# One-hots to VectorE, reciprocals to ScalarE: a graph attention layer on one core

## The chip, the core and the metric

The kernel runs on one core of a Trainium2 chip. The core has TensorE (PE, matrix products, with its weight loads shown as PEld), VectorE (DVE), ScalarE (ACT), GpSimd (POOL) and SyncE (SP), which issues most DMAs. Each has its own queue of instructions, worked off in order, and they meet by semaphores. The metric is device time in microseconds (us), of which lower is better: three timed runs, and one more execution that is profiled.

## The reference

A graph layer over 50,000 nodes of 128 features and 50,000 edges. Edges are sorted by destination in the inputs; the sums go by `src`, which is random.

```python
h = jnp.maximum(_layernorm(x, axis=-1), 0.0)
q = (h[src] @ qW).reshape(-1, 4, 32)
k = (h[dst] @ kW).reshape(-1, 4, 32)
v = (h[dst] @ vW).reshape(-1, 4, 32)
expAtt = jnp.exp(jnp.clip(jnp.einsum('ehd,ehd->eh', q, k), -10.0, 10.0))
attNorm = jax.ops.segment_sum(expAtt, src, num_segments=n_nodes)[src]
att = expAtt / (attNorm + 1e-08)
res = (att[:, :, None] * v).reshape(-1, 128)
x = x + jax.ops.segment_sum(res, src, num_segments=n_nodes)
```

## The kernel before

**First stage** (`sort_*`, 49 groups g of 1024 nodes and 1024 edges). It does two things side by side. One: the edges are sorted into 512 buckets of 98 source nodes. VectorE makes one-hots of the buckets (`e_hot`), GpSimd scales them (`e_unit`), TensorE counts with them into `p_rank`, VectorE reads the count (`e_count`, L592), makes the rank and the place matrices (`e_one`, `e_put`, L606, L611), and TensorE adds each edge's payload to a table (`p_tab`, L726). Two: each node is normalised (statistics on VectorE, L635, moments on GpSimd, `n_ln` and `n_rstd` on ScalarE, L676 and L679, eight `n_h` on ScalarE, L670), turned by TensorE (`p_hT`, L737), copied with Relu by ScalarE (`n_hT`, L654), and projected (`p_q`, L749) in two halves. ScalarE copies the first half out of PSUM (`n_q`, L659), VectorE the second (`keep`, L618). `h` goes to `h_rows`, `q` to `q_rows` in DRAM. The groups are cut in three spans (16, 16 and 17), and at each border a table is read out.

**Between the stages** VectorE squeezes the table rows of the first of four fields to the 128 edge slots of each bucket: 16 rounds of a `max` of eight and a `match_replace` that deletes them (L799, L801). TensorE turns the slots, VectorE unpacks them into columns (`dst_col`, `place_col`, function `columns`).

**Second stage** (`attend_*`, 256 steps k, two buckets each). The stages of a step, one pair after the other:
- ScalarE copies the indices (`a_idx`, L990, six steps ahead), GpSimd gathers 2x128 rows of `h` (`a_h`, L868), SyncE loads `q` and `x` and stores the result.
- ScalarE makes the one-hots of the edges' places, four steps ahead: `a_off` = |place - column| in two halves (L980), `a_hot` = relu(1 - `a_off`) (L984).
- TensorE turns `a_h` and `a_hot` three steps ahead (L1031, L1034), ScalarE copies both with Relu (`a_T`, L974), and TensorE makes each edge's q (L1023, copied as `a_qe`) and its k and v (`p_kv`, L1040) two steps ahead.
- VectorE multiplies q and k (`a_prod`, L905), sums per head (`a_att`, L916) and clips (`a_clip`, L924); ScalarE takes the exponential (L962); VectorE multiplies with v (`a_res`, L935); TensorE sums per node with the one-hot (`p_sum`, L1013, shown as p_q) in the next step.
- VectorE adds 1e-8 to that sum's denominators (`a_den`, L921), takes the reciprocal (`a_inv`, L927), multiplies (`a_mean`, L929) and adds x one step later (`a_out`, L913).

The other three fields are squeezed in the second stage, by VectorE: `squeeze` puts half a round behind each step of the loops that `SQUEEZE = (1, 5, 9, 13)` bounds, in units of eight steps, that is behind steps 8 to 103. The order on each engine is written out by hand: `step(m, b)` gives what the engine does for k = 8m + b, and `later(m, b, n, DEEP)` is the pair n steps ahead. Buffers are eight deep (`DEEP`), or two. `p_sum` is one bank.

## Time and profile before

| | us |
|---|---|
| median of three runs | 1043.9 (1040.98 to 1046.61) |
| the profiled execution | 1050.22 |
| its span | 1048.5 |
| TensorE busy | 871.4 (83%) |
| VectorE busy | 912.5 (87%) |
| ScalarE busy | 804.9 (77%) |
| GpSimd busy | 687.2 (66%) |

Busy time is summed over the whole span, and what a change is worth is read from the stretch where it acts. The first stage ends near 324 us, the squeeze between the stages near 346, and the first `a_prod` of the second stage starts at 361.59. In a row, "idle" is the time in which the engine did nothing just before the instruction, and the name behind it is what ended that time.

### The profile page before, as it was taken

How to read it: one execution, taken by the hardware profiler on the slowest of the kernel's cores; microseconds unless marked ns; L12 is line 12 of the kernel's file. 1: busy time of each engine (PE TensorE's matmuls, PEld its weight loads, DVE VectorE, ACT ScalarE, POOL GpSimd, SP SyncE). 2: the span in 40 equal slices, each digit the busy share in tenths (PEclk: the TensorE clock that was granted, in tenths of full speed). 3: DMA queues.
4: the chain of work that ended last, by engine and by line, in shares of the span. 5: the costliest groups of instructions: out<-in, count | busy, mean ns of one | idle time of the engine just before them, and what ended most of it. 6: DMA issues, size and time to landing. Idle time of an engine off the chain costs nothing.

```text
span 1048.5 us, 26883 instructions
## 1 busy us (share of the span) xinstructions
PE 871.4 (83%) x6056; PEld 736.4 (70%) x6056; DVE 912.5 (87%) x3133; ACT 804.9 (77%) x2447; POOL 687.2 (66%) x967
## 2 busy tenths in 40 slices
PE   3888888788885488889888988999989898899886
PEld 1566666666664377777777777888878787788875
DVE  8898999999997389999999999888878888888887
ACT  2788887888887377877787877888878887788884
POOL 4665666665651476777776776777767777677773
PEclk9999999999998599999999999999999999999999
DMA  3577777777763356666665666666655666566663
GB/s 107 195 260 249 244 251 252 257 264 241 246 252 138 93 154 157 165 161 158 160 162 155 163 162 158 169 163 170 166 149 164 166 164 169 160 165 166 165 170 89
DMA packets 199431, 188.66 MB, mean 180 GB/s; under 512 B 21529, under 2 KB 172433, under 8 KB 199375
## 3 DMA queue, kind: packets, MB, share of 16 engines
q1 hardware_dynamic: 182991, 154.43, 47.6%
q0 software_dynamic: 16384, 33.59, 13.6%
q8 instruction: 23, 0.38, 0.1%
q14 instruction: 33, 0.27, 0.1%
HBM read 111.04 MB, written 76.89 MB: 179 GB/s over the span
## 4 chain that ended last, share of the span: by engine, by line
issue 38%; PE 27%; POOL 18%; DMA 6%; DVE 5%; ACT 5%; POOLq 1%; ACTq 0%; DVEq 0%
POOL a_h L868 18%; PE p_q L749 9%; PE p_rank L705 8%; DMA a_h<-h_rows,a_idx 6%; PE p_hT L737 4%; ACT n_q L659 3%; PE p_tab L726 2%; PE p_tab L1031 1%; ACT a_off L980 1%; DVE t_left L801 1%; DVE t_slots L799 1%; PE p_rank L1040 1%; PE p_q L1013 1%; PE p_tab L1040 1%; PE p_tab L1034 1%
## 5 line engine op out<-in xcount | busy, mean ns | idle before, releaser
L868 POOL DMA_INDIRECT a_h<-h_rows,a_idx x512 | 492.8, 963 | 215.3 <-issue 165.5
L974 ACT ACTIVATE a_T<-p_tab 128x512 f32<-128x512 f32 x256 | 152.6, 596 | 97.8 <-PE p_tab L1034 89.3
L1031 PE MATMUL p_tab<-ident,a_h 128*128 128x128 f32 x512 | 105.9, 289 | 75.3 <-DMA a_h<-h_rows,a_idx 71.3
L1013 PE MATMUL p_q<-a_res,a_hot 128*98 128x132 f32 x1024 | 159.0, 278 | 7.8 <-DVE a_res L935 5.3
L1013 PEld LDWEIGHTS p_q<-a_res,a_hot 128*98 128x98 f32 x1024 | 140.1, 165 | 34.1 <-DVE a_mean L929 9.9
L749 PE MATMUL p_q<-q_w,n_hT 128*128 128x128 f32 (+1 forms) x784 | 110.6, 285 | 63.5 <-ACT n_q L659 57.5
L980 ACT ACTIVATE a_off<-iota_f,place_col 128x98 f32<-128x98 f32 x512 | 161.8, 367 | 0.0
L670 ACT ACTIVATE n_h<-n_x,n_bias,n_rstd 128x128 f32<-128x128 f32 (+1 forms) x392 | 160.4, 485 | 0.3 <-POOL n_bias L572 0.3
L749 PEld LDWEIGHTS p_q<-q_w,n_hT 128*128 128x128 f32 (+1 forms) x784 | 100.0, 193 | 83.1 <-ACT n_q L659 69.2
L1023 PE MATMUL p_hT<-a_q,a_T 98*128 98x128 f32 x1024 | 157.6, 276 | 0.7 <-ACT a_T L974 0.7
L1023 PEld LDWEIGHTS p_hT<-a_q,a_T 98*128 98x128 f32 x1024 | 136.6, 193 | 1.6 <-ACT a_T L974 1.1
L1040 PE MATMUL p_rank<-kv_w,a_T 128*128 128x256 f32 x512 | 132.6, 382 | 0.0
L1040 PE MATMUL p_tab<-kv_w,a_T 128*128 128x256 f32 x512 | 132.5, 382 | 0.0
L1031 PEld LDWEIGHTS p_tab<-ident,a_h 128*128 128x128 f32 x512 | 53.9, 142 | 107.9 <-issue 89.1
L984 ACT ACTIVATE a_hot<-a_off,one_col 128x196 f32<-128x196 f32 x256 | 117.2, 458 | 8.8
L548 POOL TENSOR_TENSOR e_unit<-e_hot,unit_b 128x1024 bf16<-128x1024 bf16 x49 | 93.3, 1905 | 42.2 <-DVE e_hot L586 35.5
L929 DVE TENSOR_TENSOR a_mean<-p_q,a_inv 98x256 f32<-98x256 f32 x256 | 108.6, 424 | 9.0
L913 DVE TENSOR_TENSOR a_out<-a_mean,a_x 98x256 f32<-98x256 f32 x256 | 107.0, 418 | 0.1
L916 DVE TENSOR_REDUCE a_att<-a_prod 128x8 f32<-128x256 f32 x256 | 105.3, 411 | 0.1
L921 DVE TENSOR_SCALAR a_den<-p_q 98x8 f32<-98x8 f32 x256 | 41.5, 162 | 72.2 <-PE p_q L1013 64.2
L654 ACT ACTIVATE n_hT<-p_hT 128x512 f32<-128x512 f32 (+1 forms) x98 | 58.3, 595 | 55.1 <-PE p_hT L737 54.8
L1034 PE MATMUL p_tab<-ident,a_hot 128*98 128x128 f32 x512 | 98.5, 274 | 0.1
(118 smaller groups left out, 1632.6 us busy)
## 6 DMA issues: line engine op xcount, KB each, us to landing
a_q<-q_rows SPq DMA_DIRECT2D x256, 98.0 KB
a_x<-in_x SPq DMA_DIRECT2D x255, 98.0 KB
out<-a_out SPq DMA_DIRECT2D x255, 98.0 KB
n_x<-in_x SPq DMA_DIRECT2D x48, 512.0 KB, 4.2
h_rows<-n_h SPq DMA_DIRECT2D x48, 512.0 KB, 5.1
q_rows<-n_q SPq DMA_DIRECT2D x48, 512.0 KB, 5.7
a_h<-h_rows,a_idx POOLq DMA_INDIRECT x512
n_x<-in_x SPq DMA_DIRECT2D x1, 424.0 KB
```

The costliest lines, as they stand in the source:

```text
L670: act.activation(n_h[0:parts1, b1, j, :], n_x[0:parts1, b1, j, :], ACT.Identity, bias=n_bias[0:parts1, b1, j:j + 1], scale=n_rstd[0:parts1 ...
L749: last = pe.matmul(p_q[0:parts, i * D:(i + 1) * D], n_hT[:, s, i * parts:(i + 1) * parts], q_w[:], start=True, stop=True)
L868: pool.indirect_dma_start(a_h[:, b, j, :], None, h_dram, bass.IndirectOffsetOnAxis(ap=a_idx[:, b, j:j + 1], axis=0)).then_inc(sa_h[b], 16)
L929: dve.tensor_tensor(a_mean[:, cp].rearrange("p j (h d) -> p j h d", h=HEADS), p_prev[:, :, 0:D].rearrange("p j (h d) -> p j h d", h=HEADS) ...
L974: act.activation(a_T[:, bh % 2].rearrange("p a b -> p (a b)"), p_aT[bh % 2][:], ACT.Relu).then_inc(sa_Tc, 1)
L980: act.activation(a_off[:, bh % 2, j, :], iota_f[:], ACT.Abs, scale=-1.0, bias=place_col[:, bass.ds(2 * kh + j, 1)]).then_inc(sa_off, 1)
L984: act.activation(a_hot[:, bh].rearrange("p a b -> p (a b)"), a_off[:, bh % 2].rearrange("p a b -> p (a b)"), ACT.Relu, scale=-1.0, bias=on ...
L1013: last = pe.matmul(p_sum[0:BUCKET, j * W:(j + 1) * W], a_hot[:, bp, j, :], a_res[:, c, j, :], start=True, stop=True)
L1023: last = pe.matmul(p_qe[:, j * D:(j + 1) * D], a_T[0:BUCKET, c, 2 + j, :], a_q[:, bq, j, :], start=True, stop=True)
L1031: pe.transpose(p_aT[bh % 2][:, j * 128:(j + 1) * 128], a_h[:, bh, j, :], ident[:])
L1034: last = pe.transpose(p_aT[bh % 2][0:BUCKET, (2 + j) * 128:(3 + j) * 128], a_hot[:, bh, j, :], ident[:])
L1040: last = pe.matmul(p_kv[bq % 4][:, j * 2 * D:(j + 1) * 2 * D], a_T[:, bq % 2, j, :], kv_w[:], start=True, stop=True)
```

## The change

In the first stage VectorE's copy `keep` of group g-3 moves from behind the count to behind the statistics, and ScalarE normalises six blocks before the second turning copy and two after, where it was four and four. In the second stage the one-hot is one comparison on VectorE, the denominators are inverted on ScalarE as exp(-ln(s + 1e-8)), the indices are copied eight steps ahead, and the squeezes are spread: eight rounds of the second field stand ahead of the first step, the others take two of each four steps up to step 167.

```diff
-    SQUEEZE = (1, 5, 9, 13)
+    EARLY = 8
+    SQUEEZE = (1, 5, 13, 21)
+    AHEAD = 8
...
                     count(g)
-                if dense(g - 3):
-                    keep(g - 3)
-                if ranked:
                     rank(g)
...
                     last.then_inc(sn_stats, 1)
+                if dense(g - 3):
+                    keep(g - 3)
                 if ranked:
                     put(g)
...
-                    norm(0)
+                    norm(0, 6)
...
-                    norm(1)
+                    norm(6, EG)
...
-                if b % 2 == 0:
+                if b % 4 == 0:
                     dve.max(t_top[:], t_row[:, f]).then_inc(st_top, 1)
-                else:
+                elif b % 4 == 1:
                     dve.match_replace(t_row[:, f], t_top[:], t_row[:, f], 0.0).then_inc(st_left, 1)
...
+            def squeeze_early():
+
+                for r in range(EARLY):
+                    dve.max(t_slots[:, 1, 8 * r:8 * r + 8], t_row[:, 1]).then_inc(st_top, 1)
+                    dve.wait_ge(st_top, ROUNDS + r + 1)
+                    dve.match_replace(t_row[:, 1], t_slots[:, 1, 8 * r:8 * r + 8], t_row[:, 1], 0.0).then_inc(st_left, 1)
+                    dve.wait_ge(st_left, ROUNDS + r + 1)
...
-                if before_:
-                    dve.wait_ge(sa_sum, kp + 1)
-                    dve.tensor_scalar(a_den[:, cp], p_prev[:, :, D:W], NORM_EPS, None, ALU.add).then_inc(sa_den, 1)
                 if now:
                     dve.wait_ge(sa_att, k + 1)
                     dve.tensor_scalar(a_clip[:, c], a_att[:, c], -CLIP, CLIP, ALU.max, ALU.min).then_inc(sa_clip, 1)
+                mh, bh, kh = later(m, b, 4, DEEP)
+                if there(kh, NP):
+                    need(dve, sa_sum, kh - DEEP + 1)
+                    dve.tensor_tensor(a_hot[:, bh], iota_f[:].unsqueeze(1).to_broadcast([SLOTS, 2, BUCKET]),
+                                      place_col[:, bass.ds(2 * kh, 2)].unsqueeze(2).to_broadcast([SLOTS, 2, BUCKET]),
+                                      ALU.is_equal).then_inc(sa_hot, 1)
                 if before_:
-                    dve.wait_ge(sa_den, kp + 1)
-                    dve.reciprocal(a_inv[:, cp], a_den[:, cp]).then_inc(sa_inv, 1)
                     dve.wait_ge(sa_inv, kp + 1)
...
             columns(0)
-            for k in range(DEEP):
-                step(0, k)
+            squeeze_early()
+            for k in range(-4, DEEP):
+                step(k // DEEP, k % DEEP)
...
                     act.activation(a_res[:, b % 2, :, D:W], a_clip[:, b % 2], ACT.Exp).then_inc(sa_exp, 1)
+                mp, bp, kp = later(m, b, -1, DEEP)
+                if there(kp, NP):
+                    act.wait_ge(sa_sum, kp + 1)
+                    act.activation(a_ln[:, bp % 2], p_sum[0:BUCKET, 0:2 * W].rearrange("p (j w) -> p j w", j=2)[:, :, D:W],
+                                   ACT.Ln, bias=least_col[:]).then_inc(sa_ln, 1)
+                    act.wait_ge(sa_ln, kp + 1)
+                    act.activation(a_inv[:, bp % 2], a_ln[:, bp % 2], ACT.Exp, scale=-1.0).then_inc(sa_inv, 1)
...
-                mh, bh, kh = later(m, b, 4, DEEP)
-                if there(kh, NP):
-                    need(act, sa_hot, kh - 1)
-                    for j in range(2):
-                        act.activation(a_off[:, bh % 2, j, :], iota_f[:], ACT.Abs, scale=-1.0,
-                                       bias=place_col[:, bass.ds(2 * kh + j, 1)]).then_inc(sa_off, 1)
-                    need(act, sa_sum, kh - DEEP + 1)
-                    act.wait_ge(sa_off, 2 * kh + 2)
-                    act.activation(a_hot[:, bh].rearrange("p a b -> p (a b)"),
-                                   a_off[:, bh % 2].rearrange("p a b -> p (a b)"), ACT.Relu, scale=-1.0,
-                                   bias=one_col[:]).then_inc(sa_hot, 1)
-                mi, bi, ki = later(m, b, 6, DEEP)
+                mi, bi, ki = later(m, b, AHEAD, DEEP)
```

VectorE in the second stage's loop, one step of the squeeze region, before:

```order
L913 TENSOR_TENSOR a_out<-a_mean,a_x 98x256
L916 TENSOR_REDUCE a_att<-a_prod 128x8
L921 TENSOR_SCALAR a_den<-p_q 98x8
L924 TENSOR_SCALAR a_clip<-a_att 128x8
L927 RECIPROCAL a_inv<-a_den 98x8
L929 TENSOR_TENSOR a_mean<-p_q,a_inv 98x256
L935 TENSOR_TENSOR a_res<-p_tab,a_res 128x2x128
L890 MAX t_top<-t_all 128x8
L903 REGISTER_ALU
L905 TENSOR_TENSOR a_prod<-p_tab,a_qe 128x256
```

And the same engine and place now, in a step without a squeeze (L487 and the ISA row belong to the one-hot's wait for a free buffer):

```order
L921 TENSOR_TENSOR a_out<-a_mean,a_x 98x256
L924 TENSOR_REDUCE a_att<-a_prod 128x8
L929 TENSOR_SCALAR a_clip<-a_att 128x8
L487 REGISTER_ALU
L933 ISA
L933 TENSOR_TENSOR a_hot<-iota_f,place_col 128x196
L938 TENSOR_TENSOR a_mean<-p_q,a_inv 98x256
L944 TENSOR_TENSOR a_res<-p_tab,a_res 128x2x128
L913 TENSOR_TENSOR a_prod<-p_tab,a_qe 128x256
```

`a_den` and the reciprocal are gone, and the one-hot stands between the clip and `a_mean`, which now waits for ScalarE.

ScalarE in the same loop, one step, before (`a_res` is the exponential of the attention):

```order
L962 ACTIVATE a_res<-a_clip 128x2x4
L967 ACTIVATE a_qe<-p_hT 128x256
L974 ACTIVATE a_T<-p_tab 128x512
L980 REGISTER_ALU
L980 ACTIVATE a_off<-iota_f,place_col 128x98
L980 ISA
L980 ACTIVATE a_off<-iota_f,place_col 128x98
L983 REGISTER_ALU
L984 ACTIVATE a_hot<-a_off,one_col 128x196
```

And now:

```order
L972 ACTIVATE a_res<-a_clip 128x2x4
L976 ACTIVATE a_ln<-p_q,least_col 98x8
L979 ACTIVATE a_inv<-a_ln 98x8
L984 ACTIVATE a_qe<-p_hT 128x256
L989 REGISTER_ALU
L991 ACTIVATE a_T<-p_tab 128x512
L487 REGISTER_ALU
L996 ISA
L996 ACTIVATE a_idx<-dst_col 128x2
```

The logarithm and its exponential stand directly behind the exponential of the attention, ahead of the copies; the three one-hot instructions are gone.

VectorE between the first columns and the first step, before:

```order
L885 CAST place_col<-place_i 128x128
L905 TENSOR_TENSOR a_prod<-p_rank,a_qe 128x256
L916 TENSOR_REDUCE a_att<-a_prod 128x8
L924 TENSOR_SCALAR a_clip<-a_att 128x8
L935 TENSOR_TENSOR a_res<-p_rank,a_res 128x2x128
```

And now, the last of eight early rounds and what follows it:

```order
L899 MAX t_slots<-t_all 128x8
L901 MATCH_REPLACE t_all<-t_slots,t_all 128x384
L933 TENSOR_TENSOR a_hot<-iota_f,place_col 128x196 x4
L913 TENSOR_TENSOR a_prod<-p_rank,a_qe 128x256
L924 TENSOR_REDUCE a_att<-a_prod 128x8
```

All eight rounds stand ahead of the first four one-hots, which TensorE's first transposes need.

## Rows read from the trace of the kernel before

**Rows 1.** Busy time by stretch: time, then each engine's busy time, clock, DMA, GB/s.

```profile
core 0: us, PE busy (x) PEld busy (x) DVE busy (x) ACT busy (x) POOL busy (x), PEclk, DMA share, GB/s
560.00:660.00 100.00, 88.56 (x594) 76.33 (x593) 95.48 (x368) 78.92 (x262) 70.48 (x74) 1.00 0.61 161
760.00:860.00 100.00, 89.21 (x597) 79.47 (x598) 80.79 (x299) 79.30 (x260) 71.40 (x75) 0.98 0.59 161
```

**Rows 2.** Stretches of L905, `a_prod` alone: squeeze region and the rest.

```profile
383.40:642.80 259.40, 39.49 (x96) 1.00 0.61 160
642.80:1042.70 399.90, 63.02 (x152) 1.00 0.60 161
```

**Rows 3.** Timeline of one step of the first stage: start, length, engine, instruction.

```profile
297.80 1.16 PE L749 MATMUL p_q<-q_w,n_hT 128*128 128x128 f32 x8 [1.17 <-ACT n_q L659]
299.17 0.29 ACT L676 ACTIVATE n_ln<-n_var,eps_col 128x8 f32<-128x8 f32 x1
299.50 0.21 ACT L679 ACTIVATE n_rstd<-n_ln 128x8 f32<-128x8 f32 x1
...
300.40 1.64 ACT L670 ACTIVATE n_h<-n_x,n_bias,n_rstd 128x128 f32<-128x128 f32 x4
...
302.96 0.60 ACT L654 ACTIVATE n_hT<-p_hT 128x512 f32<-128x512 f32 x1 [0.93 <-PE p_hT L737]
...
304.10 1.16 PE L749 MATMUL p_q<-q_w,n_hT 128*128 128x128 f32 x8 [1.18 <-ACT n_q L659]
```

**Rows 4.** Groups of instructions: count, busy us, mean ns, idle before, releasers.

```profile
L868 POOL DMA_INDIRECT a_h<-h_rows,a_idx x512 | 492.8, 963 | 215.3 <-issue 165.5 <-ACT a_idx L990 49.8
L913 DVE TENSOR_TENSOR a_out<-a_mean,a_x 98x256 f32<-98x256 f32 x256 | 107.0, 418 | 0.1
L618 DVE COPY n_q<-p_q 128x512 f32<-128x512 f32 x46 | 31.8, 691 | 20.2 <-PE p_q L749 19.9
```

**Rows 5.** Timeline, ScalarE in the last group's step.

```profile
321.13 0.60 ACT L654 ACTIVATE n_hT<-p_hT 128x512 f32<-128x512 f32 x1 [0.22 <-PE p_hT L737]
```

**Rows 6.** Stretch of L799 (`max`) alone; timeline, start of the second stage.

```profile
325.80:337.10 11.30, 5.04 (x9) 0.76 0.33 115
...
355.76 0.63 PE L1034 MATMUL p_tab<-ident,a_hot 128*98 128x128 f32 x2
...
361.59 0.42 DVE L905 TENSOR_TENSOR a_prod<-p_rank,a_qe 128x256 f32<-128x256 f32 x1 [12.35 <-PE p_rank L1040]
```

**Rows 7.** Timeline, one step of the second stage in the squeeze region.

```profile
499.52 0.55 DVE L890 MAX8 t_top<-t_all 128x8 f32<-128x384 f32 x1
...
499.94 0.61 PE L1013 MATMUL p_q<-a_res,a_hot 128*98 128x132 f32 x4
499.99 0.41 DVE L905 TENSOR_TENSOR a_prod<-p_tab,a_qe 128x256 f32<-128x256 f32 x1
...
500.64 0.41 DVE L916 TENSOR_REDUCE a_att<-a_prod 128x8 f32<-128x256 f32 x1
...
501.09 0.17 DVE L924 TENSOR_SCALAR a_clip<-a_att 128x8 f32<-128x8 f32 x1
...
501.35 0.21 ACT L962 ACTIVATE a_res<-a_clip 128x8 f32<-128x8 f32 x1 [0.31 <-DVE a_clip L924]
501.40 0.42 DVE L929 TENSOR_TENSOR a_mean<-p_q,a_inv 98x256 f32<-98x256 f32 x1
501.47 0.36 ACT L967 ACTIVATE a_qe<-p_hT 128x256 f32<-128x256 f32 x1
...
501.74 0.41 DVE L935 TENSOR_TENSOR a_res<-p_tab,a_res 128x256 f32<-128x256 f32 x1
...
502.07 0.08 DVE L892 MATCH_VALUE_LOAD t_all<-t_top,t_all 128x8 f32 x1
...
502.67 0.42 DVE L905 TENSOR_TENSOR a_prod<-p_rank,a_qe 128x256 f32<-128x256 f32 x1
```

**Rows 8.** Timeline, an exponential on ScalarE and the instruction that waited for it.

```profile
364.58 0.19 ACT L962 ACTIVATE a_res<-a_clip 128x8 f32<-128x8 f32 x1
...
364.81 0.42 DVE L935 TENSOR_TENSOR a_res<-p_rank,a_res 128x256 f32<-128x256 f32 x1 [2.13 <-ACT a_res L962]
```

More of the change, by code:

```diff
@@ L71, in gnn_kernel @@
     LOOPS = NP // DEEP
-    SQUEEZE = (1, 5, 9, 13)
-    assert all(hi - lo == 2 * ROUNDS // DEEP for lo, hi in zip(SQUEEZE, SQUEEZE[1:]))
+    EARLY = 8
+    SQUEEZE = (1, 5, 13, 21)
+    AHEAD = 8
+    assert all(2 * (hi - lo) == ROUNDS - (0 if n else EARLY) for n, (lo, hi) in enumerate(zip(SQUEEZE, SQUEEZE[1:])))
     NO_NODE = 1 << 20
@@ L161, in gnn_kernel @@
         t_bad = sb("t_bad", [128, 1])
-        one_col = sb("one_col", [128, 1])
         over_i = sb("over_i", [1, 1], I32)
@@ L187, in gnn_kernel @@
         a_hot = sb("a_hot", [SLOTS, DEEP, 2, BUCKET])
-        a_off = sb("a_off", [SLOTS, 2, 2, BUCKET])
+        a_ln = sb("a_ln", [BUCKET, 2, 2, HEADS])
         a_T = sb("a_T", [128, 2, 4, 128])
@@ L194, in gnn_kernel @@
         a_res = sb("a_res", [SLOTS, 2, 2, W])
-        a_den = sb("a_den", [BUCKET, 2, 2, HEADS])
+        least_col = sb("least_col", [BUCKET, 1])
         a_inv = sb("a_inv", [BUCKET, 2, 2, HEADS])
@@ L307, in gnn_kernel @@
         sa_sum = sem("sa_sum")
-        sa_off = sem("sa_off")
-        sa_den = sem("sa_den")
+        sa_ln = sem("sa_ln")
         sa_inv = sem("sa_inv")
@@ L666, in keep_last, with norm @@
                                    p_q[0:parts2, :].rearrange("p (r d) -> p r d", d=D), ACT.Copy).then_inc(sn_qv, 1)
-                def norm(half):
-                    for j in range(4 * half, 4 * half + 4):
+                def norm(lo, hi):
+                    for j in range(lo, hi):
                         act.activation(n_h[0:parts1, b1, j, :], n_x[0:parts1, b1, j, :], ACT.Identity,
@@ L887, in squeeze @@
             def squeeze(m, b, f, m0):
-                if b % 2 == 0:
+                if b % 4 == 0:
                     dve.max(t_top[:], t_row[:, f]).then_inc(st_top, 1)
-                else:
+                elif b % 4 == 1:
                     dve.match_replace(t_row[:, f], t_top[:], t_row[:, f], 0.0).then_inc(st_left, 1)
-                    dve.tensor_copy(t_slots[:, f, bass.ds((m - m0) * (4 * DEEP) + b // 2 * 8, 8)],
+                    done = 0 if f > 1 else 8 * EARLY
+                    dve.tensor_copy(t_slots[:, f, bass.ds((m - m0) * 16 + (done + b // 4 * 8), 8)],
                                     t_top[:]).then_inc(st_slots, 1)
+            def squeeze_early():
[4 more added lines that the diff above has]
+                    dve.wait_ge(st_left, ROUNDS + r + 1)
             def step(m, b):
@@ L995, in attend_scalar @@
             filled(0)
-            attend(act, step, first=-6, pauses=[(f * LOOPS // FIELDS - 1, filled) for f in range(1, FIELDS)])
+            attend(act, step, first=-AHEAD, last=NP + 1, pauses=[(f * LOOPS // FIELDS - 1, filled) for f in range(1, FIELDS)])
         def attend_tensor(pe):
             def slots_of(f):
-                pe.wait_ge(*((st_slots, ROUNDS * f) if f else (st_top, ROUNDS)))
+                pe.wait_ge(*((st_slots, ROUNDS * f - EARLY) if f else (st_top, ROUNDS)))
                 need(pe, sa_mean, DEEP * SQUEEZE[f] - 1 if f else 0)
@@ L1112, in _ @@
             dve.memset(eps_col[:], LN_EPS).then_inc(s_zero, 1)
-            dve.memset(one_col[:], 1.0).then_inc(s_zero, 1)
+            dve.memset(least_col[:], NORM_EPS).then_inc(s_zero, 1)
             dve.wait_ge(s_masks, 4)
```

## The prediction

> **What bounds the kernel now.** I read the table of stretches first [rows 1]. The second stage moves one pair of buckets per step. While VectorE also squeezes tables, it is 95% busy; later, with the squeezes done, it is at 81% and TensorE at 89%. The counts of `a_prod` give the step [rows 2]: 259.4 us for 96 steps, 2.70 us each, then 399.9 us for 152 steps, 2.63 us each. GpSimd needs two gathers a step, in the mean 963 ns each plus 165.5/512 = 0.32 us of issue [rows 4], so 2.57 us. Three engines thus lie within 5% of one another, and a loop through two of them can easily become longer than any one.
>
> The first stage is different. In the timeline of one step [rows 3] the second projection on TensorE starts at 297.80 and again at 304.10, 6.30 us later. TensorE's only wait in it is 1.17 us for ScalarE's `n_q`, ScalarE's turning copy `n_hT` in front of that waits (0.93 us) for TensorE's transpose, and the rest of TensorE's step stands without a gap. So the loop is TensorE, `n_hT`, `n_q`, TensorE. VectorE waits for TensorE there too, 20.2 us over 46 copies or 0.44 us each [rows 4], but nobody waits for VectorE.
>
> **First stage.** VectorE's copy of p_q moves behind the statistics, which takes away most of the 0.44 us wait there; the wait then appears at the next `e_count`, since TensorE's loop is untouched. I give it 0. ScalarE now does six normalisations instead of four before `n_hT`. Four last 1.64 us from start to end, some 0.39 us each, so two more cost 0.77 us, and the 0.93 us idle in front of `n_hT` covers it [rows 3]. In the last group's step, where TensorE has no further count to do, only 0.22 us are idle [rows 5]: 0.77 - 0.22 = 0.55 us late. The same shortened step stands at the two inner table borders, so up to three times 0.55; I take +1.4 us. Bounds: -20 (the whole wait counts) and +2.
>
> **Start of the second stage.** VectorE ended the first columns 12.35 us before 361.59, at 349.24 [rows 6]. Now eight squeeze rounds come first: nine `max` starts lie within 11.3 us, so 1.25 us a round, 10.0 us in all, which ends at 359.2. Only then is the first one-hot made (0.35 us, below), near 359.6. TensorE's transposes of it started at 355.76 in the old trace [rows 6]. They start 3.9 us later, and the 5.8 us from there to the first `a_prod` stay: +4 us (2 to 5). The eight rounds do fill VectorE's idle 12.35 us, but the other engines wait behind them.
>
> **The step of the second stage.** First VectorE's own work, from starts in one timeline [rows 7]: `a_prod` to `a_att` 500.64 - 499.99 = 0.65; `a_att` to `a_clip` 0.45 (a wait for its own result, so `a_den` was free beside it); `a_clip` to `a_mean` 0.31, with the reciprocal between; `a_mean` to `a_res` 0.34; `a_res` to the next instruction 0.33. Sum 2.08 us. A `max` adds 0.47 (499.52 to 499.99), a replace with its copy 0.60 (502.07 to 502.67): half of 1.07 a step, 2.62 us, close to the 2.70 measured.
>
> After the change the reciprocal leaves, and a one-hot of 128x196 enters. No such comparison is in the trace. The nearest is `a_out` on 98x256, 418 ns [rows 4]; instructions of this size let the next start after 0.33 (`a_res` in [rows 7]), and scaled by 196/256 that is 0.25 to 0.27 us of start-to-start time, 0.35 us in all. Bounds 0.08 (a clip) and 0.47 (a `max`). It stands between `a_clip` and `a_mean`.
>
> But `a_mean` now waits for ScalarE, and ScalarE's order is: exponential of the attention k, logarithm of the sums k-1, exponential of that, copies. The first of these waits for `a_clip` of the same step. So the time from `a_clip` to `a_mean` is a chain:
> - `a_clip` to ScalarE's exponential: 501.35 - 501.09 = 0.26 [rows 7];
> - to ScalarE's next, independent instruction: 501.47 - 501.35 = 0.12 [rows 7];
> - logarithm to the exponential that needs it: the first stage has the same pair on 128x8, 299.50 - 299.17 = 0.33 [rows 3];
> - that exponential to the waiting VectorE instruction: 364.81 - 364.58 = 0.23 [rows 8].
>
> Together 0.94 us in place of 0.31. The one-hot (at worst 0.08 + 0.47) is wholly inside it and costs nothing. The step is 0.65 + 0.45 + 0.94 + 0.34 + 0.33 = 2.71 us; I take 2.72 for a row's rounding. This is a closed loop: VectorE cannot begin the next `a_prod` before this `a_res`, and the next logarithm cannot begin before the next `a_clip`. The logarithm's input is ready: `a_res` of k-1 ends 0.08 us after `a_prod` starts, TensorE's sum needs some 0.61 us [rows 7], so by 0.75, while the logarithm starts at 0.65 + 0.45 + 0.26 + 0.12 = 1.48. Behind the waiting `a_mean` stand `a_res`, a squeeze and the next `a_prod`; TensorE's sum waits for `a_res`.
>
> What only the old trace cannot show: a logarithm that reads PSUM on 98 partitions. Below, the pair is as short as ScalarE's small copies allow, 0.22 instead of 0.33, step 2.61. Above, each of the chain's last three links is some 0.05 longer, step 2.86.
>
> The Trainium skill, page "ScalarE: Activation LUTs", section "What it computes", says to use VectorE's reciprocal instead of ScalarE's; this change uses neither `Reciprocal` there nor a new table, but the advice points the same way. The same page, "What ACT_TABLE_LOAD costs", gives an activation with a pointer bias about 280 ns plus 0.83 ns an element; an estimate from it is 287 ns for the logarithm, and the first stage's row has 0.29, so by it the sum would stay.
>
> **Squeezes** are no longer half a pair each step but one pair (1.07 us) in four steps, over 160 steps: 40 pairs, 42.8 us, still in VectorE's order and so on top of the loop.
>
> **ScalarE's load** falls by two `a_off` and one `a_hot`, TensorE's and GpSimd's stay. All have room in 2.72 us (2.33 us of dense TensorE work is what 89% of 2.63 gives, GpSimd 2.57), so this relief is worth nothing. Indices made 8 instead of 6 steps ahead help GpSimd start early; it then waits on buffers, not on the path.
>
> **The sum**, against the profiled execution (span 1048.5 us, 1050.2 us in all, which is 6.3 above the median of 1043.9):
> - steps 8 to 255, 248 of them: before 259.4 + 399.9 = 659.3 [rows 2]. After 248 x 2.72 = 674.6, plus 42.8, plus about 9 for the three hand-overs of columns and single late gathers (96 x 2.62 = 251.5 against 259.4 is such a loss, 8 us): 726.4. Difference +67.
> - start +4, first stage +1.4.
> - end: two more times the longer way to `a_mean`, +1.
> Together +73 us: 1124 us for a profiled execution, 1117 us against the median. Bounds of the loop's step, -0.11 and +0.14 over 256 steps: -28 and +36, so 1089 to 1153.
>
> **Rivals.**
> 1. Faster. Gathers asked for two steps earlier remove TensorE's waits and GpSimd sets all 256 steps. Place: the second stage. It decides when the loop through ScalarE is under GpSimd's 2.57 us. Then 256 x 2.57 = 658 against 681 us from 361.5 to 1042.7 [rows 2, 6], -23, with the start +4 and +1: 1026. For it: VectorE's own work falls to 2.1 + 0.17. Against it: the chain's 0.94 would have to be 0.80, and the squeezes hidden. Chance 0.08.
> 2. The first stage does go by VectorE's wait, and 20 us come off: 1097. For it the 20.2 us [rows 4]; against it TensorE's gapless loop [rows 3]. Chance 0.08.
> 3. GpSimd blocks the one-hot. The comparison reads two tensors in SBUF, and GpSimd is inside a gather 77% of the time. If it stood behind one for its rest (0 to 0.96 us), then only what exceeds the 0.59 us of cover counts, 0.07 us in the mean or 15 us: 1132. Against it: `a_out` also reads two SBUF tensors and took 418 ns in the mean of 256, where such a wait would make some 0.78 [rows 4]. The Trainium skill, page "SBUF — State Buffer", section "SBUF: two separate sides", states such an exclusive lock between VectorE with two SBUF inputs and a GpSimd instruction that reads SBUF; by that rule the 418 ns should be longer, so the trace does not show it for gathers. Chance 0.05.
> 4. No change: gain and loss cancel. It needs a loop of 2.5 us, under every link above. Chance 0.02.
> The rest, 0.77, is the forecast, including its ends.
>
> **Range.** 1085 to 1146 holds the forecast's bounds but the outermost, and rivals 2 and 3. A difference under 0.5% can't be told from none here: faster 0.08, same 0.02, slower 0.90.
>
> **What would show it.** After: `a_mean` with an idle of about 0.6 us in front of it, released by ScalarE's `a_inv`, in nearly every step; steps of 2.7 us late and 3.0 us (2.72 + 0.27) in the squeeze region, which reaches to step 168; VectorE under 85% busy and ScalarE near 60%; first-stage steps still 6.3 us; the first `a_prod` near 366. The forecast is wrong if `a_mean` waits less than 0.3 us, if the late steps are under 2.6 us, or if the first stage shrinks by more than 5 us.

## The result and the profile after

The changed kernel takes 1105.8 us in the median of four runs (1104.7 to 1106.2), against 1043.6 us (1041.0 to 1046.6) before: a ratio of 1.059 with a 95% interval of 1.056 to 1.062. It is slower, as forecast, and 11 us less so than the forecast's 1117. The profiled execution of before, 1050.2 us, lies 6.6 above its median and that of after, 1106.2, only 0.4, so the two spans, 1104.5 and 1048.5 us, differ by less: +56.0 us, where the sum had +73. The sum is 17 us too high; that the median lies only 11 under the forecast is chance, as the forecast took 6.3 us off for the profiled execution and the kernel after needed 0.4.

First the page of the kernel after: busy time of each engine, the chain that ended last, and the groups that matter (line, engine, operation, tiles, count, then busy us and mean ns, then idle time in front and what ended it).

```profile
PE 881.2 (80%) x6033; PEld 712.0 (64%) x6056; DVE 967.4 (88%) x2869; ACT 625.4 (57%) x2191; POOL 691.9 (63%) x967
...
PE 36%; DVE 36%; ACT 14%; issue 12%; DVEq 1%; ACTq 0%; POOL 0%; POOLq 0%
...
L972 ACT ACTIVATE a_res<-a_clip 128x8 f32<-128x8 f32 x256 | 53.5, 209 | 359.4 <-DVE a_clip L929 357.9
...
L938 DVE TENSOR_TENSOR a_mean<-p_q,a_inv 98x256 f32<-98x256 f32 x256 | 108.7, 425 | 87.7 <-ACT a_inv L979 86.6
...
L867 POOL DMA_INDIRECT a_h<-h_rows,a_idx x512 | 499.3, 975 | 257.6 <-issue 134.3
```

No engine is at its limit, and the chain now runs through VectorE and ScalarE, with GpSimd's 18% gone from it. VectorE's idle time sits in front of `a_mean`, 87.7 us over 256 steps, and ScalarE's in front of the exponential of the attention, 359.4 us: each of the two engines waits once per step for the other. The gathers, on the chain before, now sit idle 257.6 us in all instead of 215.3 [rows 4].

The stretches say the same: the steps (`a_prod` alone, L913), and all engines in two stretches that answer to [rows 1].

```profile
387.80:863.80 476.00, 66.19 (x160) 1.00 0.53 146
863.80:1097.50 233.70, 36.54 (x88) 1.00 0.58 155
...
560.00:660.00 100.00, 81.71 (x542) 67.48 (x543) 86.33 (x273) 47.96 (x204) 64.87 (x68) 1.00 0.53 147
940.00:1040.00 100.00, 90.51 (x601) 74.53 (x600) 84.89 (x261) 53.26 (x226) 75.23 (x75) 1.00 0.61 160
```

A step in the squeeze region takes 476.0/160 = 2.98 us. The late steps start at 863.92 (step 168) and 1097.07 (step 255), so 233.2/87 = 2.68 us each. ScalarE's busy share falls from 79 to 48 and 53%, VectorE's from 95 to 86% in the first stretch, and the kernel is slower all the same. Most of the loss is made while VectorE squeezes. Before, the same 160 steps, 8 to 167, ran from 383.42 to 812.66, 429.2 us or 2.68 each, and the 87 behind them to 1042.21, 229.6 us or 2.64 each: 47 us lost in the first part, 4 in the second. Before, in the squeeze region, VectorE's own work and its squeezes filled a step between them (95% busy, [rows 1]); now the squeezes come on top of a loop in which VectorE waits.

The timeline of one late step of after shows why (start, length, engine, line, operation; in brackets the idle time in front and what ended it).

```profile
949.64 0.42 DVE L913 TENSOR_TENSOR a_prod<-p_rank,a_qe 128x256 f32<-128x256 f32 x1
...
950.30 0.41 DVE L924 TENSOR_REDUCE a_att<-a_prod 128x8 f32<-128x256 f32 x1
...
950.75 0.23 DVE L929 TENSOR_SCALAR a_clip<-a_att 128x8 f32<-128x8 f32 x1
...
950.77 0.94 POOL L867 DMA_INDIRECT a_h<-h_rows,a_idx  x1 [1.95 <-ACT a_idx L996]
...
950.96 0.36 DVE L933 TENSOR_TENSOR a_hot<-iota_f,place_col 128x196 f32<-128x196 f32 x1
...
951.01 0.21 ACT L972 ACTIVATE a_res<-a_clip 128x8 f32<-128x8 f32 x1 [1.23 <-DVE a_clip L929]
...
951.12 0.26 ACT L976 ACTIVATE a_ln<-p_q,least_col 98x8 f32<-98x8 f32 x1
...
951.41 0.21 ACT L979 ACTIVATE a_inv<-a_ln 98x8 f32<-98x8 f32 x1
...
951.65 0.42 DVE L938 TENSOR_TENSOR a_mean<-p_q,a_inv 98x256 f32<-98x256 f32 x1 [0.32 <-ACT a_inv L979]
...
951.99 0.41 DVE L944 TENSOR_TENSOR a_res<-p_rank,a_res 128x256 f32<-128x256 f32 x1
...
952.32 0.42 DVE L913 TENSOR_TENSOR a_prod<-p_rank,a_qe 128x256 f32<-128x256 f32 x1
```

From `a_clip` (950.75) the way goes to ScalarE's exponential (+0.26), to the logarithm behind it (+0.11), to the exponential that needs it (+0.29) and back to `a_mean` (+0.24): 0.90 us, where 0.31 stood before [rows 7]. The one-hot lies inside those 0.90 us and ends 0.33 us before `a_mean` starts. GpSimd, too, has become one that waits: 1.95 us for its indices.

### The profile page after: what moved, and what is told of

Its sections match the earlier page's. It is cut to its first block, busy times and chain, and to the rows that moved or that the text cites. A ratio compares the mean times of both kernels' runs of the same rounds, so it can differ in the third digit from the quotient of the medians.

```text
span 1104.5 us, 25904 instructions
## 1 busy us (share of the span) xinstructions
PE 881.2 (80%) x6033; PEld 712.0 (64%) x6056; DVE 967.4 (88%) x2869; ACT 625.4 (57%) x2191; POOL 691.9 (63%) x967
## 4 chain that ended last, share of the span: by engine, by line
PE 36%; DVE 36%; ACT 14%; issue 12%; DVEq 1%; ACTq 0%; POOL 0%; POOLq 0%
PE p_q L748 8%; PE p_rank L704 6%; DVE a_out L921 6%; DVE a_att L924 6%; DVE a_prod L913 6%; PE p_q L1019 4%; DVE a_res L944 4%; PE p_rank L1046 4%; PE p_hT L736 4%; ACT a_inv L979 4%; ACT a_res L972 3%; DVE a_clip L929 3%; ACT a_ln L976 3%; PE p_hT L1029 3%; ACT n_q L658 2%
## 5 line engine op out<-in xcount | busy, mean ns | idle before, releaser
L867 POOL DMA_INDIRECT a_h<-h_rows,a_idx x512 | 499.3, 975 | 257.6 <-issue 134.3
L1019 PE MATMUL p_q<-a_res,a_hot 128*98 128x132 f32 x1024 | 172.0, 291 | 116.3 <-DVE a_res L944 113.7
L1019 PEld LDWEIGHTS p_q<-a_res,a_hot 128*98 128x98 f32 x1024 | 121.5, 164 | 211.8 <-DVE a_mean L938 174.0
L972 ACT ACTIVATE a_res<-a_clip 128x8 f32<-128x8 f32 x256 | 53.5, 209 | 359.4 <-DVE a_clip L929 357.9
L938 DVE TENSOR_TENSOR a_mean<-p_q,a_inv 98x256 f32<-98x256 f32 x256 | 108.7, 425 | 87.7 <-ACT a_inv L979 86.6
L1037 PE MATMUL p_tab<-ident,a_h 128*128 128x128 f32 x512 | 99.0, 274 | 6.9 <-DMA a_h<-h_rows,a_idx 6.9
L933 DVE TENSOR_TENSOR a_hot<-iota_f,place_col 128x196 f32<-128x196 f32 x256 | 92.8, 363 | 10.7
L984 ACT ACTIVATE a_qe<-p_hT 128x256 f32<-128x256 f32 x256 | 93.7, 366 | 4.1 <-PE p_hT L1029 3.1
L1046 PEld LDWEIGHTS p_rank<-kv_w,a_T 128*128 128x128 f32 x512 | 88.3, 193 | 6.8
L1046 PEld LDWEIGHTS p_tab<-kv_w,a_T 128*128 128x128 f32 x512 | 87.3, 190 | 6.5
```

The lines of the kernel that those rows point to most:

```text
L867: pool.indirect_dma_start(a_h[:, b, j, :], None, h_dram, bass.IndirectOffsetOnAxis(ap=a_idx[:, b, j:j + 1], axis=0)).then_inc(sa_h[b], 16)
L938: dve.tensor_tensor(a_mean[:, cp].rearrange("p j (h d) -> p j h d", h=HEADS), p_prev[:, :, 0:D].rearrange("p j (h d) -> p j h d", h=HEADS) ...
L1019: last = pe.matmul(p_sum[0:BUCKET, j * W:(j + 1) * W], a_hot[:, bp, j, :], a_res[:, c, j, :], start=True, stop=True)
L1037: pe.transpose(p_aT[bh % 2][:, j * 128:(j + 1) * 128], a_h[:, bh, j, :], ident[:])
L1046: last = pe.matmul(p_kv[bq % 4][:, j * 2 * D:(j + 1) * 2 * D], a_T[:, bq % 2, j, :], kv_w[:], start=True, stop=True)
```

## The experiments

My theory: the loop is `a_clip`, three small ScalarE instructions in a row, `a_mean`, and its length is due to where the pair stands in ScalarE's order, not to its own cost nor to the one-hot's. The main rivals: the one-hot on VectorE costs the time; the reordered first stage or the reordered start does; a slower pair of operations does, wherever it stands.

**The inversion back on VectorE** (the denominator's addition ahead of `a_clip`, the reciprocal behind the one-hot):

```diff
+    dve.tensor_scalar(a_den[:, cp], p_prev[:, :, D:W], NORM_EPS, None, ALU.add).then_inc(sa_den, 1)
...
+    dve.reciprocal(a_inv[:, cp], a_den[:, cp]).then_inc(sa_inv, 1)
...
-    act.activation(a_ln[:, bp % 2], ... ACT.Ln, bias=least_col[:]).then_inc(sa_ln, 1)
...
-    act.activation(a_inv[:, bp % 2], a_ln[:, bp % 2], ACT.Exp, scale=-1.0).then_inc(sa_inv, 1)
```

> The changed kernel with one part undone: the denominators are added and inverted on VectorE again (a_den, reciprocal), ScalarE has neither logarithm nor its exponential. One-hots, squeezes, early rounds, index lead and first stage stay as changed. Theory (the loop a_clip, exponential, logarithm, exponential, a_mean sets the step): VectorE's step is then 0.65 + 0.45 + about 0.6 + 0.34 + 0.33 = 2.37 us without a squeeze and 2.6 with, GpSimd needs 2.57: late steps 2.58 to 2.63, squeeze region 2.65 to 2.75, together 1043 to 1055 us, so some 50 to 60 us under the changed kernel. Rival A (the one-hot on VectorE is what costs): it is still there, so 1095 to 1106. Rival B (the spread of the squeezes costs): still there, 1090 to 1106.

Measured: 1059.3 us, ratio 1.017 (1.015 to 1.018). Of the change's 62 us some 45 are gone, so most of the loss is the inversion's. It lies 4 us above the range I gave: the late steps came out shorter than expected (step 168 starts at 834.39, step 255 at 1050.45, 2.48 us each for 2.58 to 2.63), those of the squeeze region longer (from 384.92, 2.81 for 2.65 to 2.75). The stretch and a part of the timeline of this kernel:

```profile
560.00:660.00 100.00, 86.16 (x569) 70.62 (x567) 96.94 (x358) 39.19 (x143) 67.82 (x72) 1.00 0.56 152
...
697.94 0.16 DVE L929 TENSOR_SCALAR a_den<-p_q 98x8 f32<-98x8 f32 x1
698.06 0.17 DVE L932 TENSOR_SCALAR a_clip<-a_att 128x8 f32<-128x8 f32 x1
698.28 0.36 DVE L936 TENSOR_TENSOR a_hot<-iota_f,place_col 128x196 f32<-128x196 f32 x1
...
698.56 0.20 DVE L941 RECIPROCAL a_inv<-a_den 98x8 f32<-98x8 f32 x1
698.79 0.42 DVE L943 TENSOR_TENSOR a_mean<-p_q,a_inv 98x256 f32<-98x256 f32 x1
```

VectorE is 97% busy. `a_clip` to `a_mean` is 0.73 us against 0.31 in [rows 7]: with the reciprocal at both times in it, the one-hot takes 0.42 us of VectorE's order where nothing hides it. The change hides it only because VectorE waits for ScalarE at that place.

**The pair ahead of the attention's exponential in ScalarE's order**, all else as in the changed kernel:

```diff
-    if there(k, NP):
-        need(act, sa_sum, k - 1)
-        act.wait_ge(sa_clip, k + 1)
-        act.activation(a_res[:, b % 2, :, D:W], a_clip[:, b % 2], ACT.Exp).then_inc(sa_exp, 1)
     (logarithm and exponential of k - 1)
+    if there(k, NP):
+        need(act, sa_sum, k - 1)
+        act.wait_ge(sa_clip, k + 1)
+        act.activation(a_res[:, b % 2, :, D:W], a_clip[:, b % 2], ACT.Exp).then_inc(sa_exp, 1)
```

> The changed kernel with one pair moved: ScalarE's logarithm and its exponential of pair k-1 stand ahead of the exponential of the attention of pair k instead of behind it. Nothing else. Theory: their input is ready some 0.75 us after a_prod starts, so a_inv is ready at about 1.3 us, before VectorE has finished the one-hot at about 1.5; the chain leaves the loop, VectorE's step is 2.2 us (2.5 with its share of squeezes), and GpSimd's 2.57 sets it: 256 x 2.57 = 658 against 709 for steps 8 to 255 now, total 1050 less 0 to 30, thus 1020 to 1050 us, less than before. Rival A (logarithm and exponential are too long wherever they stand): 1095 to 1106. Rival B (the one-hot on VectorE costs): 1095 to 1106.

Measured: 1017.7 us, ratio 0.976 (0.975 to 0.978). The same instructions on the same engines, one pair in another place, take 88 us less than the changed kernel and 24 us less than the kernel before. Rows of it: the `a_mean` group, `a_prod` alone over 620 us, and one step.

```profile
L938 DVE TENSOR_TENSOR a_mean<-p_q,a_inv 98x256 f32<-98x256 f32 x256 | 107.4, 419 | 16.9 <-ACT a_inv L975 16.2
...
380.00:1000.00 620.00, 101.79 (x246) 1.00 0.63 171
...
700.78 0.27 ACT L972 ACTIVATE a_ln<-p_q,least_col 98x8 f32<-98x8 f32 x1 [0.77 <-PE p_q L1019]
...
700.96 0.17 DVE L929 TENSOR_SCALAR a_clip<-a_att 128x8 f32<-128x8 f32 x1
...
701.08 0.21 ACT L975 ACTIVATE a_inv<-a_ln 98x8 f32<-98x8 f32 x1
...
701.23 0.21 ACT L979 ACTIVATE a_res<-a_clip 128x8 f32<-128x8 f32 x1
...
701.37 0.42 DVE L938 TENSOR_TENSOR a_mean<-p_q,a_inv 98x256 f32<-98x256 f32 x1
```

The logarithm is released by TensorE's sum and starts before `a_clip`; `a_mean` follows `a_clip` after 0.41 us. Its wait falls from 87.7 to 16.9 us. The step is 620/246 = 2.52 us. What sets it now takes two stretches of this kernel: GpSimd's gathers and TensorE's transposes of the gathered rows, from 560 to 660 us, where VectorE squeezes, and from 880 to 980 us, where it doesn't.

```profile
L867 POOL DMA_INDIRECT a_h<-h_rows,a_idx x80 | 77.2, 965 | 24.4 <-issue 24.1 <-ACT a_idx L996 0.3
L1037 PE MATMUL p_tab<-ident,a_h 128*128 128x128 f32 x78 | 15.0, 272 | 0.0
...
L867 POOL DMA_INDIRECT a_h<-h_rows,a_idx x79 | 77.1, 976 | 24.1 <-issue 23.2 <-ACT a_idx L996 0.9
L1037 PE MATMUL p_tab<-ident,a_h 128*128 128x128 f32 x78 | 16.1, 288 | 7.4 <-DMA a_h<-h_rows,a_idx 6.8
```

In both, busy time and issue fill the 100 us: GpSimd gathers without a pause, 1.25 us each, 2.50 a step. In the first, though, nobody waits for the gathers: TensorE's idle time in front of the transposes is 0.0, and VectorE is 96% busy. There VectorE sets the step, and GpSimd only keeps up. In the second VectorE is 89% busy and TensorE waits 6.8 us for gathered rows: there the gathers set it. Between the two, behind the last squeeze, sixteen steps (starts at 794.75 and 831.08) take only 2.27 us each, which they can as long as rows gathered ahead last.

**A small ScalarE copy put between logarithm and exponential**, at both places, as a measure of the loop. Nothing else waits for the copy.

```diff
+    act.activation(a_lc[:, bp % 2], a_ln[:, bp % 2], ACT.Copy).then_inc(sa_lc, 1)
+    act.wait_ge(sa_lc, kp + 1)
-    act.activation(a_inv[:, bp % 2], a_ln[:, bp % 2], ACT.Exp, scale=-1.0).then_inc(sa_inv, 1)
+    act.activation(a_inv[:, bp % 2], a_lc[:, bp % 2], ACT.Exp, scale=-1.0).then_inc(sa_inv, 1)
```

In the changed kernel:

> The changed kernel with one more link in the suspected chain: between logarithm and exponential ScalarE copies the 98x8 values to another tile, and the exponential waits for the copy. The result is the same. Theory (the chain is the loop): each of 256 steps grows by that link, 0.19 us of copy and some 0.03 to 0.05 of semaphore, 0.22 to 0.24 us: 56 to 61 us more, 1161 to 1168 us. Rival (ScalarE, 57% busy, has room for a small instruction): 1105 to 1112.

Measured: 1168.7 us, ratio 1.120 (1.116 to 1.124), +62.9 us for 256 copies, 0.246 each, just above what I expected. Rows of it:

```profile
951.25 0.21 ACT L981 ACTIVATE a_lc<-a_ln 98x8 f32<-98x8 f32 x1
951.49 0.21 ACT L983 ACTIVATE a_inv<-a_lc 98x8 f32<-98x8 f32 x1
951.73 0.42 DVE L940 TENSOR_TENSOR a_mean<-p_q,a_inv 98x256 f32<-98x256 f32 x1 [0.57 <-ACT a_inv L983]
```

Copy to exponential is 0.24 us start to start, and `a_mean` waits 0.57 instead of 0.32. So what is added to the pair lengthens every step by its whole length: the pair is on the path. With the pair first:

> The same extra copy in the version where logarithm and exponential stand ahead of the attention's exponential (1017.7 us). Theory: there the pair is off the loop of VectorE by some 0.05 us only and GpSimd's 2.57 us a step lies above VectorE's 2.2 to 2.5, so most of the 0.22 us goes into slack: 1018 to 1035. Rival (an instruction on ScalarE costs the same wherever it stands): 1074 to 1078.

Measured: 1027.2 us, ratio 0.984 (0.981 to 0.988), +9.5 us over the same kernel without the copy (the two were in different comparisons; by the ratios it is 8.6 us). The same extra instruction costs a seventh, so it is not the operations as such that are slow.

**The one-hots back on ScalarE**, behind `a_T` as before the change, all else changed:

```diff
-    dve.tensor_tensor(a_hot[:, bh], iota_f[:]... , place_col[:, bass.ds(2 * kh, 2)]... , ALU.is_equal).then_inc(sa_hot, 1)
...
+    for j in range(2):
+        act.activation(a_off[:, bh % 2, j, :], iota_f[:], ACT.Abs, scale=-1.0,
+                       bias=place_col[:, bass.ds(2 * kh + j, 1)]).then_inc(sa_off, 1)
...
+    act.activation(a_hot[:, bh]... , a_off[:, bh % 2]... , ACT.Relu, scale=-1.0, bias=one_col[:]).then_inc(sa_hot, 1)
```

> The changed kernel with the other part undone: one-hots on ScalarE again (a_off twice, a_hot), made before the index copy; logarithm and exponential stay on ScalarE behind the attention's exponential, squeezes and first stage as changed. Theory: the one-hot was hidden in VectorE's wait for a_inv, so without it the loop stays 2.69 us, and ScalarE's own work grows to about 2.5 us of it; only the start of the second stage gains, 3 to 4 us: 1098 to 1115 us. Rival (the one-hot on VectorE costs its 0.27 us a step): 256 x 0.27 = 69 us less, 1036 to 1045.

Measured: 1102.4 us, ratio 1.058 (1.056 to 1.060). Its stretch and the end of a step:

```profile
940.00:1040.00 100.00, 90.45 (x601) 74.48 (x600) 71.35 (x224) 89.96 (x338) 75.63 (x74) 1.00 0.62 160
...
951.78 0.42 DVE L935 TENSOR_TENSOR a_mean<-p_q,a_inv 98x256 f32<-98x256 f32 x1 [0.73 <-ACT a_inv L976]
```

VectorE is at 71% instead of 85, ScalarE at 90 instead of 53, and the late steps stay at 2.68 us. `a_mean` waits 0.73 us instead of 0.32. Where the one-hot is made is worth nothing inside this loop. Of the 3.4 us by which this kernel is below the changed one, the start gives 2.1: its first `a_prod` stands at 363.26 instead of 365.31, as the first one-hots are no longer behind the squeezes.

**The start alone**: the first four one-hots ahead of the eight early rounds.

```diff
     columns(0)
+    dve.wait_ge(s_placed, 1)
+    for k in range(-4, 0):
+        step(k // DEEP, k % DEEP)
     squeeze_early()
-    for k in range(-4, DEEP):
+    for k in range(DEEP):
```

> The changed kernel with the first four one-hots ahead of the eight early squeeze rounds instead of behind them. Theory (TensorE waited 3.7 us for the first one-hot): the second stage starts 3.5 to 4 us earlier, all else alike: 1101.5 to 1102.5 us. Rival (the start is set by the squeezes or the gathers): 1105 to 1106.

Measured: 1102.4 us, ratio 1.057 (1.053 to 1.060), 3.4 us less than the changed kernel. First, of the changed kernel, the late one-hots, TensorE's wait for them and the first step; in the fence behind it the first step with them moved.

```profile
359.72 1.18 DVE L933 TENSOR_TENSOR a_hot<-iota_f,place_col 128x196 f32<-128x196 f32 x4
360.14 0.67 PE L1040 MATMUL p_tab<-ident,a_hot 128*98 128x128 f32 x2 [3.71 <-DVE a_hot L933]
...
365.31 0.42 DVE L913 TENSOR_TENSOR a_prod<-p_rank,a_qe 128x256 f32<-128x256 f32 x1 [4.41 <-PE p_rank L1046]
```

```profile
361.87 0.42 DVE L913 TENSOR_TENSOR a_prod<-p_rank,a_qe 128x256 f32<-128x256 f32 x1 [0.95 <-DVE t_all L901]
```

**The first stage alone**, in the kernel before:

```diff
-    if dense(g - 3):
-        keep(g - 3)
-    if ranked:
...
         last.then_inc(sn_stats, 1)
+    if dense(g - 3):
+        keep(g - 3)
...
-    norm(0)
+    norm(0, 6)
...
-    norm(1)
+    norm(6, EG)
```

> The kernel before with the first stage's edits alone (VectorE's copy of p_q behind the statistics, six normalisations ahead of the second turning copy). Theory (TensorE and two ScalarE copies make the loop, VectorE has slack): no change, ratio 0.999 to 1.002; steps of the first stage still 6.29 us. Rival (VectorE's wait of 0.43 us in each of 46 steps counts): 20 us less, ratio 0.98.

Measured: 1044.3 us over ten runs, ratio 1.002 (1.001 to 1.003). VectorE's busy share in 120 to 220 us rises from 91.9 to 97.2% with the same number of matmuls (635 and 637): it no longer waits for `p_q`, but its instructions got longer (last section), which takes most of that time again. Nothing came of the two edits together. That VectorE did not pace the stage is shown only by the next run, where VectorE's work is untouched.

**What does set the first stage.** If the loop is TensorE, `n_hT`, `n_q`, TensorE, then `n_q` ahead of the second `n_hT` shortens it. In the kernel before:

```diff
     if dense(g2):
-        turn(1)
         keep()
+        turn(1)
```

> The kernel before with one change in the first stage: ScalarE's copy n_q of the first half of the projection stands ahead of the second turning copy n_hT, not behind it. Theory (the first stage's loop is TensorE, n_hT, n_q, TensorE): n_q can start when the first projection ends, during TensorE's transpose, so TensorE's 1.17 us of waiting shrinks by about 0.49 us in each of 48 steps; VectorE's 5.86 us of work becomes the next limit. Steps 5.8 to 5.9 us instead of 6.29, 18 to 23 us less: ratio 0.978 to 0.984. Rival (VectorE's copy or GpSimd holds the step): ratio 0.995 to 1.003.

Measured: 1031.1 us, ratio 0.985 (0.981 to 0.989), just short of what I expected. Rows:

```profile
296.20 1.13 PE L749 MATMUL p_q<-q_w,n_hT 128*128 128x128 f32 x8 [0.89 <-ACT n_hT L654]
...
300.95 0.60 ACT L659 ACTIVATE n_q<-p_q 128x512 f32<-128x512 f32 x1 [0.55 <-PE p_q L749]
```

The step falls from 6.30 [rows 3] to 5.98 us. TensorE's wait shrinks only from 1.17 to 0.89, as `n_hT` now stands behind a copy that itself waits 0.55 for TensorE. The loop is confirmed: the order of two ScalarE copies alone shortens it, if not by much.

**Two settings around the faster order.** If GpSimd and VectorE both stand near the limit there, then less lead for the gathers and denser squeezes must cost. Gathers' indices made 6 steps ahead instead of 8, with the pair first:

```diff
-    AHEAD = 8
+    AHEAD = 6
```

> As the version with logarithm and exponential ahead of the attention's exponential (1017.7 us), but the indices are copied six steps ahead instead of eight. Theory: with six, TensorE again waits for gathers, as it did 71 us in the kernel before, part of it on the path: 1022 to 1038 us. Rival (GpSimd's own 2.57 us a step sets the pace whatever the lead): 1016 to 1020.

Measured: 1027.4 us, ratio 0.981 (0.978 to 0.985). TensorE's wait for gathered rows goes from 17.8 to 36.1 us. Squeezes packed into the first 80 steps, half a round behind every step:

```diff
-    SQUEEZE = (1, 5, 13, 21)
+    SQUEEZE = (1, 3, 7, 11)
...
-    if b % 4 == 0:
+    if b % 2 == 0:
         dve.max(t_top[:], t_row[:, f]).then_inc(st_top, 1)
-    elif b % 4 == 1:
+    else:
...
```

> As the version with logarithm and exponential ahead of the attention's exponential (1017.7 us), but squeezes packed again: half a round behind every step of 80 steps instead of two instructions in four of 160. Eight early rounds and all else stay. Theory (VectorE's own step 2.25 us, GpSimd's 2.57): packed, VectorE needs 2.25 + 0.53 = 2.78 us in 80 steps, spread 2.51: 80 x (2.78 - 2.57) = 17 us more, 1030 to 1036. Rival (spreading is worth nothing): 1017 to 1020.

Measured: 1035.5 us, ratio 0.990 (0.986 to 0.993), with VectorE 97% busy in 400 to 500 us. By the ratios these two cost 5 us (0.981 against 0.976) and 14 us (0.990). So the thinner squeezes, part of the change, help once the loop is short. For the longer lead the intervals just touch (0.978 to 0.985 against 0.975 to 0.978); that TensorE waits twice as long for rows speaks for it.

**All that helped, together**: pair first, one-hots first, and `n_q` ahead of the second `n_hT` with normalisations split four and four.

```diff
-    norm(0, 6)
+    norm(0, 4)
...
-    turn(1)
     keep()
+    turn(1)
...
-    norm(6, EG)
+    norm(4, EG)
```

> The changed kernel with three edits: logarithm and its exponential ahead of the attention's exponential, the first four one-hots ahead of the eight early squeeze rounds, and in the first stage n_q ahead of the second n_hT with four normalisations before. Theory: 1017.7 from the first, less 3 to 4 us at the start of the second stage, less 18 to 23 us in the first stage: 990 to 998 us. If the gains overlap: 1000 to 1015.

Measured: 1001.6 us, ratio 0.957 (0.954 to 0.961): faster than both kernels, by some 45 us than the one before. It misses my estimate by 4 us and lies in the range that I gave for gains that overlap. Its first `a_prod` stands at 348.42, 16.9 us ahead of the changed kernel's; of these some 3.4 are the start's and 13.5 the first stage's, where the swap alone gave 16 by its ratio (0.0153 x 1043.6) and 14.7 by the first `a_prod` of its trace (346.92 against 361.59). Whether VectorE, 97% busy there in the new order, takes the rest was not separated.

## Where the prediction was right and where not

**The chain of the step.** Right in place and nearly in size: 0.90 us against 0.94. Link by link: 0.26 as forecast; 0.11 for 0.12; 0.24 for 0.23; logarithm to exponential 0.29 for 0.33. This link, of logarithm and exponential, was mis-sized: I took it from the first stage's pair [rows 3], which starts 0.32 to 0.33 apart in the changed kernel too. The first stage's logarithm takes 0.29 us and reads SBUF; the second's takes 0.25 and reads PSUM on 98 partitions. So the step is 2.68 us, not 2.72. The runs with the pair first and with the copy show that this chain carries the loss in the second stage. By the figures of the Trainium skill's page "ScalarE: Activation LUTs", section "What ACT_TABLE_LOAD costs", the prediction's estimate for the logarithm was 287 ns; the trace has 250 in the mean of 256, so by the measurement this form is some 37 ns shorter. The advice of the same page of the Trainium skill, section "What it computes", to take VectorE's reciprocal, which the prediction says points the same way, is given for accuracy and not for time.

**The loop's sum, the term that missed.** Steps 8 to 255 grew by 50.4 us, not 67. `a_prod` of step 8 starts at 387.90 and that of step 255 at 1097.07, so the loop took 709.2 against 726.4, 17 less. Worked back: 248 counted where the stretch holds 247 start-to-start times, 2.7 us; 0.04 a step for the link, 9.9; and in the squeeze region 160 x (2.975 - 2.68) = 47.2 us over the bare loop, where I had 42.8 and 9 for losses, 4.6. Together 17.2. The mechanism held; what missed are these sizes, all on the high side. The prediction's 2.70 us for a step of the old squeeze region is a little low too: its stretch [rows 2] ends before the next start, and from 383.42 to the start of step 104 at 645.29 it is 2.73; the sum is not touched by it.

**The one-hot is hidden.** Right in cost: moving it back gave nothing in the loop. Wrong in the idle time left ahead of `a_mean`, 0.32 us where I forecast 0.6, close to the 0.3 that I had named as a mark against the forecast. Three terms make the gap: the one-hot starts 0.21 us after `a_clip` and not 0.08 (0.13), I counted its 0.25 from start to start while an idle time counts from its end, 0.36 (0.11), and the chain is shorter (0.04). VectorE's busy share, forecast under 85%, came to 88 over the span for the same reason and the next one.

**VectorE's wait in the first stage.** Wrong in place: I had it appear again at `e_count`. It did not. Over the stage `n_q` waits 0.5 us in all instead of 20.2 [rows 4] and `e_count` 0.8, while `e_one` is busy 54.5 us instead of 37.3.

**Squeezes** at 3.0 us a step to step 168: right, 2.98. **Start** +4: right, 365.31 against 361.59 is +3.7, and the run with the one-hots first gives 3.4 of it back. Steps 0 to 7 add 0.8. **End** +1: right, from step 255 to the end 7.4 us against 6.3. **First stage** +1.4: the second stage's tables (`t_all`) start at 324.89 against 324.74, +0.15, in that trace; alone it measured 1.002, some 2 us. Steps stay at 6.3 us: six normalisations use up the cover as worked out, 0.93 - 0.77 = 0.16, shown by this row of the changed kernel:

```profile
302.78 0.60 ACT L653 ACTIVATE n_hT<-p_hT 128x512 f32<-128x512 f32 x1 [0.16 <-PE p_hT L736]
```

The shortened steps' 3 x 0.55 us did not appear; no run tells why. All parts: 3.7 + 0.8 + 50.4 + 1.1 = 56.0, the difference of the spans.

**Relief of ScalarE.** Worth nothing, as forecast: from 79 to 53% busy late in the kernel, beside longer steps; and with the one-hots back on it, at 90%, the steps are as long.

**Rivals.** The faster one, in which GpSimd's gathers set all steps, holds in part: it needs the loop under GpSimd's pace. The changed kernel does not meet that. With the pair first the loop does, and late in the kernel the gathers set 2.50 us a step; but not in all 256, as VectorE sets them while it squeezes. The second rival, 20 us from VectorE's wait in the first stage, did not come: the wait is gone and the stage as long as before. As 17 of the 20 us came back in `e_one`, the change is no clean test of it; the swap of the two ScalarE copies is.

The third, GpSimd blocking the one-hot, fell as well: `a_hot` took 363 ns in the mean of 256, with GpSimd in a gather 65 to 75% of the time (the prediction's 77% is too high, [rows 1] have 70 and 71). The prediction also expected more than `a_out`'s 418 ns by the rule of the Trainium skill, page "SBUF — State Buffer", section "SBUF: two separate sides". That rule is for a GpSimd instruction that reads SBUF, and whether a gather counts as one no run here shows. Yet the lock itself exists: the first stage shows it beside another GpSimd instruction (last section).

**What was not asked.** The prediction took the order within ScalarE as given. It worked out that the logarithm's input is ready at 0.75 and that it starts at 1.48, and passed over the 0.7 us between them. Moving the pair into that gap, and nothing else, makes the difference between 1106 and 1018 us.

## What to carry to other kernels

An instruction moved to an idle engine joins that engine's order: behind one that waits for this engine's own result, it can add its length and both hand-overs to a loop, as here with no engine over 91% busy in either stretch. Before moving it, write down when its input is ready and when its turn comes, and put it ahead of the waiting one where the first is earlier. An added instruction of known length (here 0.24 us from its start to the next) put into the suspected loop tells in one run whether the loop sets the time: +62.9 us for 256 of them where it does, 9 where it mostly does not.
